# Cross-attention on one core: the attention stage reordered, with half of its softmax row sums moved to accumulating DMAs

**Trace summary.** How to read it: one execution, slowest core, us unless ns; L and a number is a source line. 1 busy time by engine, 2 the same in 40 slices (tenths; PEclk the granted TensorE clock), 3 DMA queues, 4 the chain that set the end, 5 groups by cost and what they waited for, 6 DMA issues and landing times. The chain is left out here.

```text
span 4418.9 us, 82107 instructions
## 1 busy us (share of the span) xinstructions
PE 4240.3 (96%) x26418; PEld 2450.9 (55%) x26418; DVE 2693.0 (61%) x4874; ACT 2249.2 (51%) x3854; POOL 2687.2 (61%) x857
## 2 busy tenths in 40 slices
PE   8999997899999999999999999999999999996998
PEld 7998886444444444444444444444444444443887
DVE  3344443666666666666666666666666666653765
ACT  2222111266666666666666666666666666663111
POOL 1111112377777777777777677776777677775555
PEclk9999999699999999999999999999999999997999
DMA  5345554321212121121112212112211221104664
GB/s 172 135 161 186 200 201 145 90 51 38 65 36 49 40 65 36 36 78 40 36 36 68 48 39 58 43 41 48 65 36 36 49 70 36 35 6 138 190 193 140
DMA packets 253832, 357.34 MB, mean 81 GB/s; under 512 B 123232, under 2 KB 160480, under 8 KB 253408
## 3 DMA queue, kind: packets, MB, share of 16 engines
q1 hardware_dynamic: 227920, 272.37, 22.5%
q0 software_dynamic: 21504, 70.80, 4.2%
q10 hardware_dynamic: 3984, 8.91, 0.5%
HBM read 262.35 MB, written 88.60 MB: 79 GB/s over the span
## 5 line engine op out<-in xcount | busy, mean ns | idle before, releaser
L871 ACT ACTIVATE weights<-logit 128x512 f32<-128x512 f32 (+1 forms) x3328 | 1973.2, 598 | 1155.9 <-PE logit L714 1138.9
L652 POOL TENSOR_TENSOR sum_pool<-sum_pool,weights 128x2048 f32<-128x2048 f32 x448 | 2057.2, 4592 | 303.6 <-ACT weights L871 287.3
L714 PE MATMUL logit<-q_sb,k_sb 98*128 98x512 f32 (+1 forms) x3328 | 1446.0, 439 | 37.1 <-issue 34.1
L825 DVE CUSTOM_DVE_ANT_0 masked_row<-score,mask_max,half_max 128x804 f32<-128x804 f32 x1024 | 1080.2, 1055 | 580.0 <-PE score L687 514.6
L825 DVE CUSTOM_DVE_ANT_0 masked_row<-score,mask_max 128x800 f32<-128x800 f32 x1024 | 1014.4, 991 | 419.6 <-PE score L687 306.2
L687 PE MATMUL score<-k_sb,q_sb 96*128 96x400 f32 (+1 forms) x4096 | 1157.4, 365 | 29.0 <-DMA k_sb<-k_parts 11.1
L714 PEld LDWEIGHTS logit<-q_sb,k_sb 98*128 98x128 f32 (+1 forms) x3328 | 614.8, 185 | 761.6 <-ACT weights L871 638.9
L724 PE MATMUL mixed<-weights,v_sb 128*32 128x256 f32 (+1 forms) x10752 | 1000.6, 444 | 0.0
L687 PEld LDWEIGHTS score<-k_sb,q_sb 96*128 96x128 f32 x4096 | 753.6, 194 | 395.1 <-issue 155.5
L652 POOL TENSOR_TENSOR sum_pool<-weights 128x2048 f32<-128x2048 f32 x64 | 294.3, 4598 | 599.7 <-ACT weights L871 599.7
L724 PEld LDWEIGHTS mixed<-weights,v_sb 128*32 128x32 f32 x10752 | 212.1, 108 | 413.2 <-issue 395.4
(11 more groups left out here) (84 smaller groups left out, 2830.5 us busy)
## 6 DMA issues: line engine op xcount, KB each, us to landing
q_sb<-q_parts SPq DMA_DIRECT2D x192, 256.0 KB, 4.0
k_sb<-k_parts SPq DMA_DIRECT2D x192, 200.1 KB, 5.3
rows<-in_ctx SPq DMA_DIRECT2D x26, 1024.0 KB, 5.2
landing<-in_mask_Bx1xSxS_ff SPq DMA_DIRECT2D x32, 800.5 KB, 5.1
mask_max<-in_mask_Bx1xSxS_ff SPq DMA_DIRECT2D x32, 800.5 KB, 6.4
rows<-in_x SPq DMA_DIRECT2D x16, 1024.0 KB, 5.4
q_parts<-o_hi POOLq DMA_DIRECT2D x64, 256.0 KB, 2.3
q_parts<-o_lo POOLq DMA_DIRECT2D x64, 256.0 KB, 3.1
```

Of the source, the lines that this page charges most:

```text
L652: nc.gpsimd.tensor_tensor(sum_pool[s % 2][:], first[:], weights[buffer(s, st)][:], ALU.add).then_inc(pool_added, 1)
L714: last = nc.tensor.matmul(bank[0:w, :], k_sb[s][:, keys], q_sb[s][:, h, :], start=True, stop=not masked, skip_group_check=masked)
L825: nc.vector.tensor_tensor_reduce(masked_row[j][:].rearrange("p (c s) -> p c s", c=2), score[j][:, :, 0:w], mask_max[:, lt, s0:s0 + 2 * w]. ...
L871: nc.scalar.activation(weights[buffer(s, st)][0:w, h, :], logit[h % 2][0:w, :], ACT.Exp).then_inc(exp_done, 1)
```

**Timings so far.**

| what | value |
|---|---|
| time, median of 3 runs | 4426.97 us (4420.94 to 4431.41) |
| profiled execution, its time and span | 4420.6 us, 4418.9 us |
| busy, share of the span: PE / DVE / ACT / POOL | 96% / 61% / 51% / 61% |
| stretch 800 to 4070 us (attention): PE, DVE, ACT, POOL busy | 3160.14, 2121.37, 2043.71, 2361.93 us |
| mean granted TensorE clock, whole span and that stretch | 0.977, 0.98 of full speed |
| maxima on DVE (L825), 800 and 804 wide, mean of one | 991 and 1055 ns |
| a DMA of 1024 KB into SBUF (`rows<-in_ctx`), issue to landing | 5.2 us |

**Computes.**

```python
def _gqa_forward(hidden_state, encoder_hidden_state, encoder_attention_mask, Wq, bq, Wk, bk, Wv, bv, Wo, bo, gamma, beta):
    q = hidden_state @ Wq + bq
    k = encoder_hidden_state @ Wk + bk
    v = encoder_hidden_state @ Wv + bv
    q = q.reshape(b, l, KVH, GROUPS, HD).transpose(0, 2, 3, 1, 4)
    k = k.reshape(b, s, KVH, HD).transpose(0, 2, 1, 3)
    v = v.reshape(b, s, KVH, HD).transpose(0, 2, 1, 3)
    scores = jnp.einsum('bkgld,bksd->bkgls', q, k) * scale
    scores = scores + encoder_attention_mask[:, :, None, :, :]
    attn = jax.nn.softmax(scores, axis=-1)
    out = jnp.einsum('bkgls,bksd->bkgld', attn, v)
    out = out.transpose(0, 3, 1, 2, 4).reshape(b, l, H)
    out = out @ Wo + bo
    x = out + hidden_state
    mu = jnp.mean(x, axis=-1, keepdims=True)
    var = jnp.var(x, axis=-1, keepdims=True)
    return (x - mu) * jax.lax.rsqrt(var + EPS) * gamma + beta
```

**Modification.** The order of TensorE's work in a step is now spelled out in one string: L is a logits product, S a score piece, M a mix, T the turn of the maxima, P the denominators' product. What follows from the diff:

- Every mix is whole (512 queries); the 16 half mixes of a step become 8 whole ones.
- TensorE's `total` of the four REST tiles is gone. REST is now tiles 2, 5, 8 and 11: GpSimd starts DMAs that add tiles 5, 8 and 11 (1 MB each, within SBUF) onto tile 2's buffer and that buffer onto GpSimd's own sum of the nine other tiles. TensorE's product with ones is left once a step.
- The logit banks are three, used in turn by L, T and P; the bank `denom` is gone. The weight buffers are eight instead of six.
- VectorE's maxima are plain `tensor_reduce` over PSUM, without adding the mask. A mask that isn't zero is added by TensorE and loaded only then; before, `mask_max` was loaded always. One small reduction a step joins the halves.
- One slice of Wo instead of three is loaded during the attention, seven instead of five at the start of the output stage.

```diff
-EARLY = 3
+EARLY = 1
-    LAG = 2
-    POOL = (0, 1, 3, 4, 6, 7, 8, 9, 10)
-    REST = tuple(st for st in range(ST) if st not in POOL)
+    REST = (2, 5, 8, 11)
+    POOL = tuple(st for st in range(ST) if st not in REST)
     RINGS = (4, 2)
+    BASES = 2
+    ORDER = "LMSLSLLMSLSLLMSLLSLMSLLSLLSLMSLLSLMSLLSLLSLMSLLSLMSLLSLLSLMSLLSLPMLSLSLLMSLSLTLSLMLSLLSLLSLMSLSLLLS"
+    FIRST_MIX = 2
+    LO_AT = 25
+    BANKS = 3
+    USES = [k for k in ORDER if k in "LTP"]
...
     def buffer(s, st):
+        if st == REST[0]:
+            return s % BASES
         tiles, size, first = ring(st)
         return first + (s * len(tiles) + tiles.index(st)) % size
...
-        weights = [sb(f"weights{i}", [P, G, LQ]) for i in range(sum(RINGS))]
+        weights = [sb(f"weights{i}", [P, G, LQ]) for i in range(BASES + sum(RINGS))]
-        logit = [held.enter_context(nc.psum_tensor(f"logit{i}", [P, LQ], F32)) for i in range(2)]
+        logit = [held.enter_context(nc.psum_tensor(f"logit{i}", [P, LQ], F32)) for i in range(BANKS)]
-        denom = held.enter_context(nc.psum_tensor("denom", [P, LQ], F32))
...
+            def add_rest(quad, s, k):
+                step, st = quad * QUAD + s, REST[k]
+                pool.wait_ge(exp_done, quad * (QUAD * ST * G) + (s * ST + st + 1) * G)
+                if k == 1:
+                    pool.wait_ge(mix_done, quad * (QUAD * ST) + (s * ST + REST[0] + 1 + MIX0))
+                else:
+                    pool.wait_ge(rest_added, step * (16 * (len(REST) - 1)) + 16 * (k - 1))
+                pool.sem_inc(pool_seen, 1)
+                pool.dma_start(weights[buffer(s, REST[0])][:], weights[buffer(s, st)][:], accum_op=ALU.add).then_inc(rest_added, 16)
+
+            def merge(step, s):
+                pool.wait_ge(pool_added, step * NPOOL + NPOOL)
+                pool.wait_ge(rest_added, step * (16 * (len(REST) - 1)) + 16 * (len(REST) - 1))
+                pool.sem_inc(pool_seen, 1)
+                pool.dma_start(sum_pool[s % 2][:], weights[buffer(s % QUAD, REST[0])][:], accum_op=ALU.add).then_inc(rest_merged, 16)
+
+            def sums(quad, s, first=False):
+                for n in range(NPOOL):
+                    for k, st in enumerate(REST):
+                        if k and POOL[n] < st < POOL[n + 1]:
+                            add_rest(quad, s, k)
+                    add(quad, s, n)
+                    if n == 0 and not first:
+                        merge(quad * QUAD + (s - 1), s - 1)
...
-            def total(quad, tile):
-                s, st = tile // ST % QUAD, tile % ST
-                if st == REST[0] and not (isinstance(quad, int) and quad * QUAD + s == 0):
-                    pe.wait_ge(denom_copied, quad * QUAD + s)
-                pe.wait_ge(exp_done, quad * (QUAD * ST * G) + (tile + 1) * G)
-                w = min(P, S - st * P)
-                sum_heads(denom, ones[0:w, :], weights[buffer(s, st)], w, st == REST[0], False)
-
-            def denominators(step, par):
-                pe.wait_ge(pool_added, step * NPOOL + NPOOL)
-                sum_heads(denom, ones[:], sum_pool[par], P, False, True).then_inc(denom_done, 1)
+            def denominators(step, s):
+                pe.wait_ge(rest_merged, step * 16 + 16)
+                sum_heads(logit[SUMS % BANKS], ones[:], sum_pool[s % 2], P, True, True).then_inc(denom_done, 1)
...
+                    for work in ORDER:
+                        if work == "L":
+                            logits(quad, s, u, masked)
+                        elif work == "T":
+                            if not (last and s == QUAD - 1):
                                 turn(quad, s + 1)
+                        elif work == "P":
+                            if not (first and s == 0):
+                                bank_free(quad, s, u)
+                                denominators(quad * QUAD + (s - 1), s - 1)
+                        elif work == "M":
+                            if not (first and tile < 0):
+                                mix(quad, tile)
+                            tile += 1
+                        else:
+                            m = NROW * (s + 1) + LEAD + k // 2
+                            if not (last and m >= QUAD * NROW):
+                                scores(quad, m, k % 2, masked)
+                            k += 1
+                        u += work in "LTP"
...
-                nc.vector.tensor_tensor_reduce(
-                    masked_row[j][:].rearrange("p (c s) -> p c s", c=2), score[j][:, :, 0:w],
-                    mask_max[:, lt, s0:s0 + 2 * w].rearrange("p (c s) -> p c s", c=2), 1.0,
-                    half if j else -FMAX, ALU.add, ALU.max, whole if j else half).then_inc(max_done, 1)
+                nc.vector.tensor_reduce(half_max[m // NROW % 2][:, k % G, k // G, j:j + 1], score[j][:, :, 0:HALVES[j][2]], mybir.AxisListType.XY, ALU.max).then_inc(max_done, 1)
+                if k == NROW - 1 and j:
+                    step, par = quad * QUAD + m // NROW, m // NROW % 2
+                    dve.wait_ge(max_done, n + (2 + MAX0))
+                    nc.vector.tensor_reduce(row_max[par][:], half_max[par][:], mybir.AxisListType.X, ALU.max).then_inc(row_done, 1)
```

More of the change, by code:

```diff
@@ L423, in attend @@
     LEAD = 6
-    LAG = 2
-    POOL = (0, 1, 3, 4, 6, 7, 8, 9, 10)
-    REST = tuple(st for st in range(ST) if st not in POOL)
+    REST = (2, 5, 8, 11)
+    POOL = tuple(st for st in range(ST) if st not in REST)
     RINGS = (4, 2)
[L428 to L439, removed]
-    NPOOL = len(POOL) - 1
+    BASES = 2
+    NPOOL = len(POOL) - 1
+    ORDER = "LMSLSLLMSLSLLMSLLSLMSLLSLLSLMSLLSLMSLLSLLSLMSLLSLMSLLSLLSLMSLLSLPMLSLSLLMSLSLTLSLMLSLLSLLSLMSLSLLLS"
+    FIRST_MIX = 2
+    LO_AT = 25
+    assert [ORDER.count(k) for k in "LSMTP"] == [ST * G, 2 * NROW, ST, 1, 1]
+    BANKS = 3
+    USES = [k for k in ORDER if k in "LTP"]
+    assert len(USES) % BANKS == 0
+    TURN, SUMS = USES.index("T"), USES.index("P")
     QB = 4
@@ L443, in attend, with exists, bank_before @@
     NB = L // LQ
+    def exists(step, u):
+        k = USES[u]
+        return -1 <= step < NSTEP - 1 if k == "T" else step >= (k == "P")
+    def bank_before(step, u):
+        while True:
+            u -= BANKS
+            if u < 0:
+                step, u = step - 1, u + len(USES)
+            if step < -1:
+                return None
+            if exists(step, u):
+                return step, u
     def ring(st):
-        return (POOL, RINGS[0], 0) if st in POOL else (REST, RINGS[1], RINGS[0])
+        return (POOL, RINGS[0], BASES) if st in POOL else (REST[1:], RINGS[1], BASES + RINGS[0])
     def buffer(s, st):
+        if st == REST[0]:
+            return s % BASES
         tiles, size, first = ring(st)
@@ L546, in load_step, with load_mask_max @@
                 sp.dma_start(v_sb[j][0:SLAST, ST - 1, :], v_dram[bass.ds(b * S + (ST - 1) * P, SLAST), cols]).then_inc(v_in[j], 16)
[L548 to L556, removed]
+            def load_mask_max(a):
+                with sp.If(any_mask > 0):
+                    for lt in range(NLT):
+                        sp.wait_ge(max_done, a * (2 * NROW * KVH) + 2 * G * (lt + 1))
+                        sp.sem_inc(sync_seen, 1)
+                        sp.dma_start(mask_max[:, lt, :], mask_flat[bass.ds(a * LQ + lt * P, P), :]).then_inc(mask_in[lt], 16)
             def load_mask_exp(a):
@@ L577, in store, with store_sums @@
                 sp.dma_start(a_dram[bass.ds(step, 1)].rearrange("a p l -> (a p) l"), mixed_sb[par][:]).then_inc(mixed_stored[par], 16)
+            def store_sums(step, par):
                 sp.wait_ge(denom_copied, step + 1)
@@ L599, in batch @@
                         if n == KVH - 2 and not final:
[L600 to L604, removed]
+                            load_mask_max(a + 1)
+                        if not (first and lq == 0 and n == 0):
+                            store_sums(step - 1, (n - 1) % 2)
                         if not (final and n == KVH - 1):
                             shift(step + 1, (n + 1) % QB)
-                        if n == KVH - 2 and not final:
-                            for lt in range(2, NLT):
-                                mask_landed(a + 1, lt)
             load_step(0, 0, 0)
-            for lt in range(NLT):
-                load_mask(0, lt)
+            load_mask_max(0)
             load_step(0, 0, 1)
-            for lt in range(NLT):
-                mask_landed(0, lt)
             load_step(0, 0, 2)
@@ L654, in _, with clamp_max @@
             pool.wait_ge(flag_done, 1)
             any_mask = pool.value_load(flag[0:1, 0:1], min_val=0, max_val=1)
-            with pool.Fori(0, NLQ) as a:
-                with pool.If(any_mask > 0):
[L658 to L666, removed]
+            def clamp_max(a, lts):
+                for lt in lts:
+                    pool.wait_ge(mask_in[lt], a * 16 + 16)
+                    pool.sem_inc(mask_max_seen, 1)
```

(129 more changed lines are left out.)

93 lines of the change are left out of this document (48 added, 45 removed).

**Estimate beforehand.** TensorE was taken to bound the attention: 7.6 us less a step, 486 us over 64 steps, plus some 8 us at the start, less a few us each for Wo slices and GpSimd, gave 3945 us, between 3850 and 4120.

**After the run.** New time over old: 0.9002, so faster.

The changed kernel takes 3978.64 us (median, 3976.48 to 3989.59) against 4423.95 us for the kernel before: ratio 0.9002, 95% interval 0.8972 to 0.9032. The profiled execution of the changed kernel spans 3987.9 us, that of before 4418.9 us, so 431 us are to be found in the two traces.

The account below looks back on a forecast made before the run.

Parts of the forecast that it names:

- That TensorE bounds the attention: Attention: TensorE sets the step of 49.7 us; ScalarE's exponents fill 31 us, GpSimd's additions 37 us, VectorE's maxima 33 us.
- The allowance for a gain that sticks on GpSimd: GpSimd in the attention: nearly a second bound at 40 us a step, so a few us more than the sum.
- the way to a slower kernel: GpSimd's accumulating DMAs take 15.6 us each, some 51 us a step, kernel about 4510 us; slower given 0.06.
- Four sums of 0.99 us gone, 4.0 us a step: TensorE in each attention step: four sums of a rest tile, 0.99 us each to the next product, removed, 4.0 us.
- Whole mixes for halves and fewer gaps, 1.2 and 2.4 us a step: TensorE's step: sixteen 0.57 us half mixes become eight 0.99 us whole ones, 1.2 us; twelve blocks fewer, 2.4 us.
- the 0.2 us a block: Gaps around TensorE's blocks: an estimated 0.2 us saved for each of twelve blocks fewer, third logit bank helping, 2.4 us.
- 486 us: Attention's steps: 7.6 us less each, 42.1 us left, gives 486 us over 64 steps.
- some 12 us: Losses set against the gain: a few us for five to seven late Wo slices, a few us for GpSimd.
- the 8 us forecast: Start of the attention: the mask's tile no longer ahead of the first maxima gives back some 8 us.

**Why the prediction was right in time and direction, and what it missed about the third bank.**

**The cause.** The change takes 7.6 us off each regular step of the attention, 48.9 to 41.3 us, and 63 such distances would make 476 us. (A regular step is one in which TensorE does not jump to the next round of its loop.) It does so in two pieces. Taking the rest sums off TensorE is worth 4.0 us: the kernel before with nothing but these sums left out had a step of 44.8 us and took 4169 us. The other 3.5 us come from the new order of the work with whole mixes, and they exist only with the third bank: the changed kernel with two banks instead of three had a step of 47.3 us, 6.0 us more, and took 4392 us, almost the old time.

**Where the third bank earns its 6.0 us.** In the new order two logits products follow one another directly 17 times a step. These are means over the regular steps, from the start of one product to the start of the next:

| from, to | before | before, all mixes whole | changed, two banks | changed |
|---|---|---|---|---|
| logits, next logits | 1 of 340 ns | 14 of 359 ns | 17 of 388 ns | 17 of 238 ns |
| score piece, logits behind it | 30 of 184 ns | 32 of 264 ns | 32 of 238 ns | 32 of 185 ns |
| last product of a whole mix, logits behind it | 523 ns | 523 ns | 523 ns | 523 ns |

With two banks the second logits product of a pair waits until ScalarE has emptied a bank (its weight load stood 0.48 us for ScalarE in one such place); that makes 2.6 of the 6.0 us. Another 1.7 us lie between score pieces and the logits behind them, 0.9 us between logits and the mix behind them, and 0.8 us around the turn and the denominators' product. Behind a mix the bank changes nothing.

The old order parts nearly every two logits products by a score piece or a half mix, so two banks cost it little. Taking its halves out, and nothing else, made 14 pairs and longer distances behind score pieces, 4.3 us of standing in all against the work saved: the step was 2.2 us longer, 51.1 us, the kernel 4561 us. The old order with three banks was not run; from the distances above a third bank had little to remove there, which is an estimate.

**That TensorE bounds the attention** was right, before and after. GpSimd was the one to fear, since its eight additions and four issues fill the step after the change almost whole. With the four DMAs left out its idle time ahead of seven of its eight additions grew from 37.0 to 177.3 us, but the step stayed at 41.2 us and the kernel at 3988 us. The allowance for a gain that sticks on GpSimd was not needed. Its DMAs took 7.4 us each, where 10.4 us had been reckoned from twice the 5.2 us of a plain one; the way to a slower kernel, 15.6 us each, did not come about. The Trainium skill, "DMA: Bandwidth & Descriptors", section "Anatomy of one DMA — SWDGE (gpsimd) path", gives 2.0 us and the bytes at 436 GB/s for a DMA from GpSimd; for 1 MB that is 4.4 us, an estimate by that page. The trace does not agree for these accumulating ones: 7.4 us.

**Four sums of 0.99 us gone, 4.0 us a step:** right, 4.0 us measured. None of the waits around them went with them.

**Whole mixes for halves and fewer gaps, 1.2 and 2.4 us a step:** the sum, 3.6 us, met the 3.5 us that were measured, and with the third bank in place its parts are near too. Eight whole mixes for sixteen halves had been priced at 1.2 us and eight gaps of 0.2 us, 2.8 us; cutting them into halves again in the changed kernel cost 2.3 us, 0.29 us a block (a step of 43.6 us, 4130 us). The 0.8 us for the other four gaps stand against 1.2 us, from 44.8 us in the old order without the sums to these 43.6 us; the new order, the DMAs, the plain maxima, the denominators' product in a logit bank and the two more weight buffers lie in that together, and of these only the DMAs were taken out alone (0.1 us).

What was wrong is the bank. The prediction read its help from a weight load that stood 0.41 us behind a half mix, took it for a part of the 0.2 us a block, and had no way to lose by it. But the logits product behind a half mix starts 309 ns after the half's last product with two banks and with three; that stand of the weight load cost nothing. The bank works elsewhere, between neighbouring logits products, and it is a condition of the whole second piece: with two banks the new order takes 47.3 us with whole mixes and 48.6 us with halves, 2.5 and 3.8 us more than the old order without the sums. Nothing in the prediction would have warned of that, so that its 3.6 us came out right is in part luck.

Nor does the total of the weight loads' waits for a bank show where a bank is missing: it was 9.9 us a step before (474.1 us in 48 steps), 10.6 us with all mixes whole, 8.9 us in the changed kernel with two banks and 1.8 us with three, though the first lost little by it and the third 6.0 us.

**Why less came than forecast.** The forecast was 3945 us, a gain of 482 us; the time was 3979 us, and in the two profiled executions, of which that of the changed kernel is the slowest of its four, the gain was 431 us. Of the 51 us between them 10 us are the regular steps, 476 us over 63 distances in place of 486 us. The rest lies outside them: 38 us in the long steps and 23 us behind the last turn, where the prediction had allowed some 12 us ("a few" for the slices of Wo and a few for GpSimd), less 7.5 us more than forecast at the start.

- Thirteen of the 63 steps were not regular. There TensorE, at the jump to its loop's next round, stands for 3.1 to 4.0 us (2.3 to 2.9 us before the change), and then mostly works at a low granted clock. These steps were 4.5 us longer than the others before the change and are 7.4 us longer after it, 38 us in all. The prediction took a mean over all steps as if each were alike. These two lines are stretches behind such a jump, before and after (columns: length, busy us and instructions of PE, PEld, DVE, ACT, POOL, granted clock, DMA share, GB/s):

```profile
2033.00:2037.00 4.00, 4.00 (x15) 1.74 (x15) 1.00 (x2) 1.19 (x2) 0.00 (x0) 0.60 1.04 240
```

```profile
2191.00:2203.00 12.00, 11.76 (x42) 5.83 (x43) 3.98 (x4) 4.55 (x8) 6.37 (x3) 0.57 0.95 206
```

  The granted clock of 0.5 is the 1.2 GHz level. TensorE had stood for 2.8 us before the first stretch and 3.4 us before the second. 3.4 us of idling and half of the 10.2 us at the low level make 8.5 us, close to the 8.1 us by which that step, 49.4 us, is longer than 41.3 us; before, 2.8 us and half of 3.4 us make 4.5 us, and the step was 4.4 us longer. After the change the low level lasts from 3.4 to 13.7 us behind a jump, before it from nothing (twice) to 6.8 us. Why it lasts longer stays open. The length of the stand does not settle it: one of 3.9 us was followed by 3.4 us at the low level, one of 3.4 us by 10.2 us. It is not the DMAs, since without them the long steps took 49.9 us. The Trainium skill, "TensorE: Matmul & The Clock Gate", section "What's actually happening", says that the gate follows how busy TensorE has been; the fall behind all thirteen stands after the change and eleven of thirteen before it agrees with that.

- Behind the last turn the changed kernel lost 23 us: the last logits product came 5.7 us sooner after the turn, and from there to the end it took 28 us more. From the last logits product to the output stage's first DMA 11.9 us became 29.5 us, since the last rest tile's DMA, the joining DMA and the product with ones now follow one another; with the DMAs left out it was 16.0 us. And on the chain that ended last the output stage's products begin 48.0 us after its start (3582.1 to 3630.1), 31.5 us before. There the seven late slices of Wo stand with their low parts, 14.5 us; of the five before, the low parts ran beside the products. The first 21 products run before 3630.1 us, in the gaps of the low parts, and make the last stretch 5.7 us shorter:

```profile
3613.30 2.29 DVE a_lo L1158
3615.59 14.47 DVE wo_lo L1150 x7
...
3630.10 345.07 PE acc L1103 x1515
```

```profile
4052.84 2.30 DVE a_lo L1093
4055.15 0.23 issue
4055.38 350.76 PE acc L1038 x1536
```

- The start gained 15.5 us, twice the 8 us forecast. VectorE's first maximum came 11.1 us earlier (774.7 in place of 785.8 us), since it no longer waits for the mask's tile, and then a pair of plain maxima followed each 2.12 us, a pair with the mask each 2.36 us.

In the trace: 15.5 us at the start and 438 us over 63 steps (476 less 38), less 23 us behind the last turn, make the 431 us.

**What to carry to other kernels.**

Where one engine fills a bank and another empties it, look at the places where two fillings follow one another directly, and compare the distance between their starts with what it is when a bank is surely free: 388 and 238 ns here, 17 times a step. One more bank can then be worth more than the work saved, 6.0 us beside a step of 41.3 us, and an order made for three banks is a loss with two. Waits of weight loads that lie beside a running product don't tell this. A mean over steps hides the ones at a loop's jump, so read the step from one event to the next and count the long ones apart. Work moved off the bounding engine onto a chain of DMAs cost nothing in the steady part, where the chain kept pace (41.3 us with it, 41.2 us without), but it shows once at the end, where nothing is left to hide it (29.5 us with it, 16.0 us without).

**What the hardware showed that was not expected.**

- An engine can be busy for nearly all of a step without setting it: GpSimd was busy for 118.3 of 122 us in three stretches of regular steps, and freeing 259 us ahead of its additions over the run moved nothing.
- An accumulating DMA of 1 MB within SBUF landed after 7.4 us (7.0 us for the joining one), not twice the 5.2 us of a plain load of that size; its issue held GpSimd for 0.87 us, and the additions beside it took 4733 ns in place of 4586 ns without these DMAs.
- After stands of 3.2 and 3.4 us in the same run TensorE's granted clock was 0.5 for 6.8 us and for 10.2 us, so the same jump cost 5.6 us (a step of 46.9 us) and 8.1 us (49.4 us).
- A half mix more cost TensorE 0.29 us a step with three banks (2.3 us for eight), though it adds no columns. A weight load that stood 0.41 us for a bank behind a half mix delayed nothing: the next logits product began 309 ns after the half's last product with two banks and with three.
